# Fewer filler products around the state rows of a selective scan, and an earlier product of z with its sigmoid

## What was changed

On TensorE the two fillers ahead of the first state rows and the three ahead of their turn go. The turn of the first half stands before the wait for the eighth factor, and one filler stands after that wait. On GpSimd the product of z with its sigmoid, which stood between the inputs of groups 3 and 4, stands directly behind `du_pre`, the first product of delta and u.

```diff
@@ GpSimd
             ch.then(pool.tensor_tensor(du_pre[:, :, :], delta_pre[:, :, 0:T], u[:, :, 0:T], ALU.mult), du_pre_ready)
 
+            pool.wait_ge(z_sigmoid, HALVES)
+            pool.wait_ge(z_centred, HALVES)
+            ch.then(pool.tensor_tensor(y_gate_t[:, :, :], z_minus[:, :, :], z_exp[:, :, :], ALU.mult), ygate_ready)
             pool.wait_ge(delta_ready, 1)
             ch.then(pool.tensor_tensor(du[:, :, :], delta[:, :, :], u[:, :, T:L], ALU.mult), du_ready)
             ch.behind()
             for g in range(BY_DVE, GROUPS):
-                if g == 4:
-                    pool.wait_ge(z_sigmoid, HALVES)
-                    pool.wait_ge(z_centred, HALVES)
-                    ch.then(pool.tensor_tensor(y_gate_t[:, :, :], z_minus[:, :, :], z_exp[:, :, :], ALU.mult), ygate_ready)
                 pool.wait_ge(b_copied, g // 2)
@@ TensorE
             pe.wait_ge(factor_ready, 4)
-            keep_warm(2, bank[6])
             state_rows(0)
             pe.wait_ge(b_copied, 2)
             spread(WIDE_BANK, 0, 12, b_ready)
+            state_turn(0)
             pe.wait_ge(factor_ready, 8)
-            keep_warm(3, bank[2])
-            state_turn(0)
+            keep_warm(1, bank[2])
             state_rows(1)
```

## The computation

```python
# a block of four parts; the change lies in the first
x = x + tanh(g_xattn[0]) * ssm(ctx_1024, layernorm(x), ...)
x = x + tanh(g_ffn[0])   * moe(layernorm(x), ...)
x = x + tanh(g_xattn[1]) * cross_attention(layernorm(x), ctx_1024, ...)
x = x + tanh(g_ffn[1])   * moe(layernorm(x), ...)

# the part ssm: 256 channels, 16 states to a channel, 256 steps in time
delta = softplus(dt_proj_w @ dt_lo + dt_proj_b)
A = -exp(A_log)
def step(state, xs):
    d_t, B_t, C_t, u_t = xs
    state = state * exp(d_t[..., None] * A) + (d_t * u_t)[..., None] * B_t[:, None, :]
    return state, einsum('ben,bn->be', state, C_t)
y = scan(step, 0, ...) + D * u
y = y * silu(z)          # z is the normalised x
```

## The kernel as it stood

| what | value |
|---|---|
| median of 3 executions | 109.5 us (109.47 to 109.65) |
| the profiled execution, its own time | 109.23 us |
| its span on the slowest core | 107.5 us (cores: 106.6 to 107.5) |
| TensorE busy | 101.2 us, 94% of the span, 802 products |
| VectorE busy | 69.4 us, 65% |
| ScalarE busy | 71.4 us, 66% |
| GpSimd busy | 46.5 us, 43% |
| fillers (L1052) | 48, 14.2 us busy |
| chain that ended last, by engine | TensorE 64%, VectorE 15%, ScalarE 15% |

### One profiled run, no edit

The page is one execution under the profiler, slowest core; times in us unless marked ns, Lnnn a source line. Parts: engine busy times, 40 slices in busy tenths (PEclk is TensorE's granted clock), DMA queues, the critical chain, the costliest instruction groups (busy, mean ns, idle before and its releaser), DMA issues.

```text
span 107.5 us, 2245 instructions; the slowest of 8 cores (106.6 to 107.5 us)
## 1 busy us (share of the span) xinstructions
PE 101.2 (94%) x802; PEld 68.6 (64%) x802; DVE 69.4 (65%) x174; ACT 71.4 (66%) x156; POOL 46.5 (43%) x87
## 2 busy tenths in 40 slices
PE   6999999999999999999999998898999999999990
PEld 2477433667889755676779753456766666468870
DVE  0099899969989618995851057599879348743201
ACT  4468979799995078795959631899998724433310
POOL 6388759998999940892000006466420000000000
PEclk9999999999999999999999999999999999999999
DMA  2897999999999999823245300000000000000001
GB/s 42 203 261 189 311 293 301 340 315 308 293 315 325 343 325 316 311 79 95 82 134 153 128 0 0 0 6 0 0 6 0 6 0 0 3 0 0 0 3 49
DMA packets 5691, 14.86 MB, mean 138 GB/s; under 512 B 736, under 2 KB 2528, under 8 KB 5608
## 3 DMA queue, kind: packets, MB, share of 16 engines
q1 hardware_dynamic: 5680, 14.72, 44.9%
HBM read 14.20 MB, written 0.52 MB: 137 GB/s over the span
## 4 chain that ended last, share of the span: by engine, by line
PE 64%; DVE 15%; ACT 15%; issue 3%; POOL 0%; DVEq 0%; POOLq 0%
PE bank L1238 17%; PE bank L1260 11%; ACT bank L599 5%; PE bank L1052 5%; PE bank L1199 4%; PE bank L1344 3%; PE bank L1118 3%; PE bank L1249 3%; PE bank L1305 3%; DVE early L765 2%; PE bank L1334 2%; ACT room L701 2%; PE bank L1295 2%; ACT room L707 2%; DVE room L994 1%
## 5 line engine op out<-in xcount | busy, mean ns | idle before, releaser
L1238 PE MATMUL bank<-w_gu,xnt 128*128 128x384 f32 (+4 forms) x80 | 25.2, 461 | 0.1
L1238 PEld LDWEIGHTS bank<-w_gu,xnt 128*128 128x128 f32 x80 | 14.7, 189 | 8.1 <-issue 0.8
L1052 PE MATMUL bank<-warm 128*128 128x512 bf16 x48 | 14.2, 417 | 0.9 <-DVE mean_of L754 0.9
L960 DVE SCALAR_TENSOR_TENSOR experts_room<-experts_room,weight,bank 128x176 f32<-128x176 f32 (+9 forms) x25 | 7.7, 356 | 10.4 <-ACT experts_room L658 10.3
L1260 PE MATMUL bank<-w_down,experts_room 128*128 128x256 f32 (+1 forms) x56 | 13.6, 381 | 0.0
L658 ACT ACTIVATE experts_room<-bank,rstd_m 128x384 f32<-128x384 f32 (+2 forms) x10 | 5.5, 552 | 9.2 <-PE bank L1238 9.2
L989 DVE TENSOR_REDUCE mx<-bank 128x2 f32<-128x512 f32 x16 | 9.9, 683 | 2.6 <-PE bank L1305 2.6
L1260 PEld LDWEIGHTS bank<-w_down,experts_room 128*128 128x128 f32 (+1 forms) x56 | 9.9, 190 | 1.3 <-issue 0.3
L599 ACT ACTIVATE bank<-delta,a_neg 128x127 f32<-128x127 f32 x32 | 9.7, 365 | 0.0
L828 DVE TENSOR_TENSOR_SCAN room<-bank,room 128x512 f32<-128x512 f32 x8 | 9.4, 1214 | 0.4 <-ACT bank L599 0.4
L731 ACT ACTIVATE room<-bank 128x512 f32<-128x512 f32 x16 | 8.8, 598 | 0.6 <-PE bank L1334 0.3
(11 more groups left out here) (227 smaller groups left out, 187.4 us busy)
## 6 DMA issues: line engine op xcount, KB each, us to landing
w_gu<-in_gu SPq DMA_DIRECT2D x6, 768.0 KB, 15.2
w_down<-in_down SPq DMA_DIRECT2D x8, 384.0 KB, 14.7
k_stack<-scratch SPq DMA_DIRECT2D x9, 128.0 KB
w_gu<-in_gu SPq DMA_DIRECT2D x1, 777.0 KB, 9.0
w_gu<-in_gu SPq DMA_DIRECT2D x1, 776.0 KB, 16.5
w_down<-in_down SPq DMA_DIRECT2D x2, 256.0 KB, 19.7
w_gu<-in_gu SPq DMA_DIRECT2D x1, 512.0 KB, 16.1
kvs<-in_kv SPq DMA_DIRECT2D x1, 384.0 KB, 5.5
```

What stands on the lines that cost most here:

```text
L1052: pe.matmul(spare[:, 0:FILL], warm.broadcast_to([P, P]), warm.broadcast_to([P, FILL]), start=True, stop=True)
L1238: last = pe.matmul(banks[c % 2][:, 0:cols.stop - cols.start], xnt[:, e, :], w[:, e, cols], start=(e == 0), stop=(e == 1))
```

## Forecast, written ahead of the run

TensorE's order was taken to set the pace, with ScalarE and GpSimd taking over. Between ScalarE's 0.44 us and the earlier scans' 0.6 us it took 0.5 us: 109.5 less 0.5, 109.0 us, 8 in 10 between 108.75 and 109.35 us.

## Timing with the edit

About level: a run takes 0.46% less time than it did.

The changed kernel took 108.94 us (median of 6 executions, 108.82 to 109.27) against 109.54 us before (6 executions beside them, 109.3 to 109.69). The ratio is 0.9954 with a 95% interval of 0.9935 to 0.9973: faster by 0.30 to 0.71 us.

What follows compares the result with a forecast made beforehand.

Steps and rivals of the forecast that it cites:

- The fillers on the chain: TensorE ahead of the first state rows: without two fillers of 0.22 us each, ScalarE's decays begin 0.44 us earlier, about 21.24 us.
- ScalarE paces the later scans, so its 0.44 us reaches the end: End of the scan part: later scans wait for ScalarE and keep its 0.44 us; 0.5 us taken overall.
- the 0.6 us of the earlier scans: Start of the scans: the second half of the state releases the first scan, and earlier scans keep 0.6 us.
- The second half of the state, 0.6 us earlier: TensorE behind the first half: one of three fillers (0.82 us) stays, the turn moves ahead; path 0.6 us earlier.
- The move of z fills a wait of 1.22 us on GpSimd, free of charge: GpSimd's inputs: the 0.73 us product of z falls into the 1.22 us wait for delta.
- the forecast of 24.3 us: GpSimd ahead of its product with C: free at about 24.3 us, where inputs occupied it until about 25.02 us.
- Both halves of the change are needed together: GpSimd's product with C can use the earlier first scan only if the move of z frees GpSimd.
- The clock does not fall: TensorE's granted clock: a fall from fewer fillers and new short waits, for some 109.9 us, was thought unlikely; slower 0.06.
- The experts pass the gain on: From 38.28 us TensorE works without a gap through the experts, so that part starts earlier and passes on the gain.

Runs made afterwards that it cites:

- all eight kernels: The kernel before (109.54 us), the changed kernel (108.94 us) and six variants with parts of the change left out, put back, taken alone or fillers added (109.03 to 109.84 us).

## Review

### Why the prediction was right, and where two of its steps failed

Times of events are counted here from the first exponent product of the same core; "the part" is the selective scan, which ends with VectorE's product `y_gated`.

The main cause: two filler products of 0.22 us each stood on TensorE directly ahead of the state rows of the first half, and those rows, with the four small products of B right behind them, release two copies on ScalarE and then its 32 decay instructions, which pace the end of this part. With only these two fillers taken out of the kernel before, the part ended 0.44 us earlier and the kernel took 109.03 us, against 109.48 us for the kernel before beside it (ratio 0.9957; the whole change gave 0.9954, with 108.94 us). With only these two put back into the changed kernel the part ended where it did before, at 22.10 us, and the time was 109.51 us (ratio 1.0008, 0.9993 to 1.0022). With two more in that place of the kernel before the part ended 0.43 us later and the kernel took 109.84 us (ratio 1.0032).

**The fillers on the chain.** Forecast: the decays begin 0.44 us earlier, and nothing else holds the state rows back. Right: 7.26 us for 7.70 us after the first exponent product.

**ScalarE paces the later scans, so its 0.44 us reaches the end.** Right as to ScalarE. The prediction took 0.5 us for the whole, between 0.44 us and the 0.6 us of the earlier scans. It should have taken 0.44 us alone: the part ends behind the seventh group, whose scan waits for ScalarE's decays, and a lead of the earlier groups is waited away before it. Timeline of VectorE in the kernel before, core 4, the scans of the seventh and eighth groups:

```profile
31.64 2.39 DVE L828 TENSOR_TENSOR_SCAN room<-bank,room 128x512 f32<-128x512 f32 x2 [0.21 <-ACT bank L599]
```

That is 9.96 us after the first decay (21.68 us). On every core of all eight kernels 9.95 to 10.01 us passed from the first decay to this scan and 4.43 to 4.50 us from there to `y_gated`, wherever the first scan stood. The part's end moved from 22.10 to 21.66 us.

**The second half of the state, 0.6 us earlier.** Mis-sized, and what it had beyond the two fillers was without effect. The first scan came 0.54 us earlier (9.45 us for 9.99 us), and the two fillers gave 0.44 us of that: with them alone gone it began at 9.55 us. The second state rows ran into a new wait, for VectorE's last product of the steps. Timeline of TensorE in the changed kernel, core 4, with the idle time before the row in brackets:

```profile
21.25 1.08 PE L1132 MATMUL bank<-room,b_steps 128*32 128x128 f32 x32 [0.19 <-DVE room L805]
```

With the three fillers and the old order of the turn restored, the first scan lost 0.10 us of that lead and the end of the part lost nothing. The 0.44 us themselves were not idle, by an estimate from one core. On core 2 of the changed kernel, where the first scan came late, GpSimd worked through its seven products with C without a gap and `y_gated` came 10.42 us after the first of them. With that first product still at 11.36 us, as before, the part could then not have ended before 21.78 us. The two fillers held back both the decays and the first scan; no run moved the decays alone.

**The move of z fills a wait of 1.22 us on GpSimd, free of charge.** This step failed. The product did land in that wait, but VectorE was computing the very delta that GpSimd waits for, and the two got in each other's way. Timelines of core 4, first of the changed kernel, then, in the second block, the same step of the kernel before:

```profile
13.87 0.80 POOL L457 TENSOR_TENSOR du_pre<-delta_pre,u 128x256 f32<-128x256 f32 x1
14.07 0.39 DVE L785 SCALAR_TENSOR_TENSOR room<-bank,room 128x256 f32<-128x256 f32 x1
...
14.70 0.72 POOL L461 TENSOR_TENSOR y_gate_t<-z_minus,z_exp 128x256 f32<-128x256 f32 x1
14.85 0.85 DVE L788 SCALAR_TENSOR_TENSOR room<-room 128x256 f32<-128x256 f32 x1
15.81 0.42 DVE L791 TENSOR_TENSOR delta<-room 128x256 f32<-128x256 f32 x1
...
16.31 0.73 POOL L463 TENSOR_TENSOR du<-delta,u 128x256 f32<-128x256 f32 x1 [0.89 <-DVE delta L791]
```

```profile
14.90 0.43 DVE L789 SCALAR_TENSOR_TENSOR room<-room 128x256 f32<-128x256 f32 x1
```

VectorE's step of softplus took 0.85 us; before it took 0.43 us. `du` began 2.38 us after the first exponent for 1.95 us before. GpSimd finished its inputs at 10.64 us (24.64 less 14.00, core 1), where it was 11.04 us before and the forecast of 24.3 us would be 10.32 us. So of the 0.73 us of the product 0.40 us was gained. On core 2 of the changed kernel an earlier step (L786) ran beside both of GpSimd's products and took 1.37 us for 0.43 us; there the first decay came 0.17 us and the end of the part 0.22 us later than on the other cores. That the move cost this much there is likely from the trace, but no run shows it by itself. The Trainium skill, "SBUF — State Buffer", section "Who interferes with whom", says that a VectorE instruction with two inputs in SBUF contends with a GpSimd instruction that reads SBUF, and that the order of issue decides which of them waits. The trace agrees: the step with two SBUF inputs began 0.15 us after the moved product and doubled, 0.43 to 0.85 us, while an earlier step (L785), with one of its inputs in PSUM, ran beside another product of GpSimd and took 0.39 us both before and after.

**Both halves of the change are needed together.** This step failed too. TensorE's part without the move of z ended this part of the kernel at 21.65 us, like the whole change, in 109.07 us; the move of z without TensorE's part gave 109.47 us (ratio 1.0013, 0.9997 to 1.0029). The forecast priced GpSimd's readiness for its first product with C, and did not follow its seven products to the last. That the later scans wait for ScalarE in any case was part of the same forecast and should have decided it.

**The clock does not fall.** Right: the granted clock was 1.00, the level of 2.4 GHz, from 13 to 38 us on every core after the change.

**The experts pass the gain on.** Right: from `y_gated` to the last instruction went 71.4 us on every core before and after.

In the sum the error was small, 109.0 us forecast and 108.94 us measured. The medians differ by 0.60 us and the traces by 0.44 us; 0.44 us is a ratio of 0.9960, which lies inside the measured interval. What is above it I take for the spread of the starts and not for a further effect, since the traces show no other stretch that became shorter.

### What to carry to other kernels

Price a filler product by who waits behind it, not by its engine's busy share. TensorE was at 94% before and after, and of the fillers touched only the two ahead of work that released the pacing engine cost anything at the end, 0.22 us each.

When several edits help the start of a pipeline, follow the end back instead, here to the seventh group: a lead of the first groups is worth only what the releaser of that group lets through. And before moving work into an engine's wait, look at what the others run in that wait, above all the instruction that ends it.

### What the runs showed of the hardware that was not expected

Counted from a fixed event inside the kernel, intervals of over 20 us repeated within 0.07 us on the cores of one kernel, two single cores apart, and between kernels with the same number of fillers ahead of the first state rows, while the event itself began anywhere from 12.82 to 14.43 us in one execution of the changed kernel. Most of that spread arises at the start. On core 0 the first float32 products took twice as long as on core 2 (timelines of TensorE, the changed kernel, core 0 and then core 2):

```profile
4.20 2.09 PE L1078 MATMUL bank<-firsts 128*128 128x259 f32 x4
6.09 1.43 PE L1082 MATMUL bank<-ang_room 128*128 128x256 f32 x4
```

```profile
3.83 1.04 PE L1078 MATMUL bank<-firsts 128*128 128x259 f32 x4
4.70 1.03 PE L1082 MATMUL bank<-ang_room 128*128 128x256 f32 x4
```

Both cores show a granted clock of 1.00 in this stretch, so the row of the clock does not explain it. Between the second of these groups and the first exponent product lie 8.34 us on core 0 (6.09 to 14.43) and 8.12 us on core 2 (4.70 to 12.82), so of the 1.61 us between the cores 1.39 us were there at that point. A difference of 0.4 us between two kernels is smaller than this and can't be read from the spans of two profiled executions.
